# The last stretch of a mixture-of-experts layer: where sums are stored, who loads the last rows, and where the last x tiles are put

## The edit

The stores of the sums of tiles 16 to 19 are issued ahead of GpSimd's wait for the routed rows. SyncE loads only the first four `hT` tiles of the second part; ScalarE issues the other eight, each behind the split of an earlier tile. The x tiles 28 to 31 are put into the four `made` tiles (which held routed products until they were stored) and not into `sums` again, so no load of x waits for a store of the second part, and SyncE issues the 12 last stores behind all its loads. `combine` follows `draw` by three tiles and not four.

```diff
-    RING, OUTS, WAYS, SUMS, STAGES, LAG, ACCS, BEHIND = 4, 4, Plan.WAYS, Plan.SUMS, 3, 4, 5, 7
+    RING, OUTS, WAYS, SUMS, STAGES, LAG, ACCS = 4, 4, Plan.WAYS, Plan.SUMS, 3, 3, 5
+    LATE = tiles - RING
+        def total(t):
+            return sums[t % SUMS] if t < LATE else made[t - LATE][:, :]
 # SyncE
                 def load_sum(t):
-                    if t - SUMS >= FIRST:
-                        sp.wait_ge(last_out[t % SUMS], 16 * sums_stored(t % SUMS, FIRST, t))
-                    elif t >= SUMS:
+                    if t >= SUMS:
                         sp.wait_ge(sum_out[t % SUMS], 16 * sums_stored(t % SUMS, 0, t))
+                def load_late(t):
+                    slot = t - LATE
+                    sp.wait_ge(rows_out[slot], 16 * (rows_stored(PARTS - 1, slot) + 1))
+                    sp.dma_start(total(t), one(x_t, t)).then_inc(late_in[slot], 16)
-                for t in range(FIRST, tiles):
-                    load_shared(SHARED + t - FIRST, t)
-                    load_sum(t)
-                    if t - BEHIND >= FIRST:
-                        store_last(t - BEHIND)
-                for t in range(tiles - BEHIND, tiles):
+                for t in range(FIRST, LATE):
+                    if t < FIRST + RING:
+                        load_shared(SHARED + t - FIRST, t)
+                    load_sum(t)
+                for t in range(LATE, tiles):
+                    load_late(t)
+                for t in range(FIRST, tiles):
                     store_last(t)
 # GpSimd
                 for t in range(tiles):
+                    if t == FIRST:
+                        for done in range(FIRST - WAYS, FIRST):
+                            store_sum(done)
                     if t in (0, FIRST):
                         for slot, st in enumerate(rows_out):
                             pool.wait_ge(st, 16 * (rows_stored(part, slot) + 1))
-                    if t >= WAYS and t - WAYS < FIRST:
+                    if WAYS <= t < FIRST:
                         store_sum(t - WAYS)
 # ScalarE
+                def load_shared(g, t):
+                    act.wait_ge(low, g + 1)
+                    act.dma_start(src[g % RING][:, :], one(hT, t).rearrange("p c n -> p (c n)")).then_inc(src_in[g % RING], 16)
-                for g in range(SHARED + 1, SHARED + tiles - FIRST):
-                    high_shared(g)
+                for t in range(FIRST + 1, tiles):
+                    high_shared(SHARED + t - FIRST)
+                    if t + RING - 1 < tiles:
+                        load_shared(SHARED + t + RING - 1 - FIRST, t + RING - 1)
 # VectorE: draw(t) waits for late_in[t - LATE] from tile 28 on; draw and combine work on total(t)
```

More of the change, by code:

```diff
@@ L2467, in experts @@
     COMBINED_BY = {4 + t * (ROUTED_TILES[1] - 4) // FIRST: t for t in range(FIRST)}
-    assert len(COMBINED_BY) == FIRST
+    LATE = tiles - RING
+    assert len(COMBINED_BY) == FIRST and FIRST + SUMS == LATE
     parts = ("high", "low")
@@ L2499, in experts @@
         sum_in, sum_out = [sem(f"sum_in{i}") for i in range(SUMS)], plan.sum_out
+        late_in = [sem(f"late_in{i}") for i in range(RING)]
         last_out = [sem(f"last_out{i}") for i in range(SUMS)]
@@ L2538, in load_sum @@
                 def load_sum(t):
-                    if t - SUMS >= FIRST:
-                        sp.wait_ge(last_out[t % SUMS], 16 * sums_stored(t % SUMS, FIRST, t))
-                    elif t >= SUMS:
+                    if t >= SUMS:
                         sp.wait_ge(sum_out[t % SUMS], 16 * sums_stored(t % SUMS, 0, t))
                     source = shared_t if t < FIRST else x_t
-                    sp.dma_start(sums[t % SUMS], one(source, t)).then_inc(sum_in[t % SUMS], 16)
+                    sp.dma_start(total(t), one(source, t)).then_inc(sum_in[t % SUMS], 16)
+                def load_late(t):
+                    slot = t - LATE
+                    sp.wait_ge(rows_out[slot], 16 * (rows_stored(PARTS - 1, slot) + 1))
+                    sp.dma_start(total(t), one(x_t, t)).then_inc(late_in[slot], 16)
                 def load_part(t):
@@ L2552, in store_last @@
                     sp.wait_ge(summed, t + 1)
-                    sp.dma_start(one(y_t, t), sums[t % SUMS]).then_inc(last_out[t % SUMS], 16)
+                    sp.dma_start(one(y_t, t), total(t)).then_inc(last_out[t % SUMS], 16)
                 for t in range(FIRST):
@@ L2738, in draw @@
                     g = SHARED + t - FIRST
-                    dve.wait_ge(sum_in[t % SUMS], 16 * (t // SUMS + 1))
+                    if t < LATE:
+                        dve.wait_ge(sum_in[t % SUMS], 16 * (t // SUMS + 1))
+                    else:
+                        dve.wait_ge(late_in[t - LATE], 16)
                     dve.wait_ge(multiplied, g + 3)
-                    dve.tensor_tensor(sums[t % SUMS], out_ps[g % OUTS][:, :], sums[t % SUMS], ALU.add).then_inc(drawn, 1)
+                    dve.tensor_tensor(total(t), out_ps[g % OUTS][:, :], total(t), ALU.add).then_inc(drawn, 1)
                 def combine(t):
@@ L2748, in combine @@
                     dve.wait_ge(plan.gathered[t % WAYS], 16 * TOP * (t // WAYS + 1))
-                    dve.scalar_tensor_tensor(sums[t % SUMS], fetched(t, 0), plan.weight[:, 0, t:t + 1], sums[t % SUMS],
+                    dve.scalar_tensor_tensor(total(t), fetched(t, 0), plan.weight[:, 0, t:t + 1], total(t),
                                              ALU.mult, ALU.add).then_inc(weighted, 1)
                     dve.wait_ge(weighted, t + 1)
-                    dve.scalar_tensor_tensor(sums[t % SUMS], fetched(t, 1), plan.weight[:, 1, t:t + 1], sums[t % SUMS],
+                    dve.scalar_tensor_tensor(total(t), fetched(t, 1), plan.weight[:, 1, t:t + 1], total(t),
                                              ALU.mult, ALU.add).then_inc(summed, 1)
```

## The program it belongs to

```python
fx = x.reshape(S, Cx)                                     # 4096 x 512, layer-normed
shared_out = _swiglu(fx @ w_shared_in) @ w_shared_out
probs = jax.nn.softmax(fx @ w_gate + gate_bias, axis=-1)
top_val, top_idx = jax.lax.top_k(probs, K)                # K = 2 of E = 8 experts
wdense = jnp.zeros((S, E)).at[jnp.arange(S)[:, None], top_idx].add(top_val)
hid = _swiglu(fx @ w1_shared)
for e in range(E):
    routed_out = routed_out + wdense[:, e:e + 1] * (hid @ w2[e])
x = x + shared_out + routed_out
```

## Baseline

| what | before |
|---|---|
| time of the three runs, median | 3945.95 us |
| the profiled execution's own time | 3949.41 us |
| its span | 3947.6 us |
| last routed product copied out | 3883.85 us into the span |
| TensorE busy, 3880 to 3900 | 17.64 of 20 us, clock 1.00 of full speed |
| TensorE busy, 3900 to 3920 | 14.05 of 20 us, clock 0.83 |
| TensorE busy, 3920 to 3940 | 10.51 of 20 us, clock 0.88 |
| DMA traffic in the same three windows | 176, 303 and 260 GB/s |
| DMA traffic, 3820 to 3840 | 406 GB/s |
| one gather on GpSimd (two per tile) | 0.99 us to issue, 4.3 us median to landing |
| loads of `hT`, issue to landing, median | 4.6 us |

### One profiled run, no edit

One profiled execution on the slowest core, in us unless ns is written; L12 is line 12 of the kernel. 1 busy time (PEld: TensorE's weight loads), 2 busy tenths in 40 slices (PEclk: granted clock), 3 DMA queues, 4 the chain that ended last, 5 costly groups with the idle time before them and its releaser, 6 DMA issues. The chain is left out here.

```text
span 3947.6 us, 63765 instructions
## 1 busy us (share of the span) xinstructions
PE 3813.9 (97%) x19160; PEld 2546.1 (64%) x19161; DVE 2409.6 (61%) x6222; ACT 1442.7 (37%) x1793; POOL 1486.7 (38%) x842
## 2 busy tenths in 40 slices
PE   8999999999998999999999999999999999988997
PEld 6888888888877444444444444444444777766885
DVE  6444444444457688878888888888887533424245
ACT  3111121132233454545555455544554312113332
POOL 1000000000013766776666766667764122220033
PEclk9999999999999999999999999999999999998999
DMA  4001000145554322222211222222202343328587
GB/s 155 32 32 32 32 32 32 60 168 180 189 180 166 85 56 57 53 56 56 45 35 37 56 56 57 56 57 53 56 20 83 123 146 111 106 95 275 165 306 277
DMA packets 224707, 381.84 MB, mean 97 GB/s; under 512 B 17544, under 2 KB 102056, under 8 KB 224428
## 3 DMA queue, kind: packets, MB, share of 16 engines
q1 hardware_dynamic: 197196, 309.73, 27.1%
q0 software_dynamic: 13120, 43.00, 2.9%
q10 hardware_dynamic: 14112, 25.70, 1.7%
HBM read 229.71 MB, written 148.66 MB: 96 GB/s over the span
## 5 line engine op out<-in xcount | busy, mean ns | idle before, releaser
L1096 DVE CUSTOM_DVE_ANT_0 xf_unread<-xa_mx_ps,mask_q 128x402 bf16<-128x402 f32 x1984 | 1034.0, 573 | 293.9 <-PE xa_mx_ps L1089 157.0
L1712 ACT ACTIVATE probs<-xa_scores 128x1024 f32<-128x1024 f32 (+1 forms) x416 | 417.6, 1024 | 417.4 <-PE xa_scores L1586 412.1
L1712 ACT ACTIVATE xa_probs<-xa_scores 128x1024 f32<-128x1024 f32 (+1 forms) x416 | 417.3, 1024 | 399.8 <-PE xa_scores L1586 399.8
L1586 PE MATMUL xa_scores<-mask_t,ident_b 128*128 128x512 bf16 (+1 forms) x1664 | 549.6, 388 | 0.0
L1547 POOL TENSOR_TENSOR xa_sums<-xa_sums,probs 128x1024 f32<-128x1024 f32 x220 | 519.7, 2383 | 18.1 <-POOL xa_sums L1547 14.5
L1547 POOL TENSOR_TENSOR xa_sums<-xa_sums,xa_probs 128x1024 f32<-128x1024 f32 x220 | 519.6, 2382 | 18.2 <-POOL xa_sums L1547 15.6
L1089 PE MATMUL xa_mx_ps<-xa_kp,queries 96*128 96x402 f32 x1024 | 364.2, 417 | 1.5
L1089 PE MATMUL xa_mx_ps<-xf_kp,queries 96*128 96x402 f32 x960 | 340.9, 417 | 0.0
L1580 PE MATMUL xa_scores<-queries,xf_kp 97*128 97x512 f32 (+1 forms) x832 | 284.4, 423 | 15.8 <-ACTq L1734 8.2
L1089 PEld LDWEIGHTS xa_mx_ps<-xa_kp,queries 96*128 96x128 f32 x1024 | 181.7, 189 | 174.1 <-DVE xf_maxima L1096 113.5
L1580 PE MATMUL xa_scores<-queries,xa_kp 97*128 97x512 f32 (+1 forms) x832 | 285.3, 424 | 1.8 <-ACT probs L1712 1.8
(11 more groups left out here) (394 smaller groups left out, 7396.7 us busy)
## 6 DMA issues: line engine op xcount, KB each, us to landing
ex_src<-sorted_in SPq DMA_DIRECT2D x78, 256.0 KB, 2.7
sorted_out<-ex_made ACTq DMA_DIRECT2D x78, 256.0 KB, 2.5
queries<-qT_high SPq DMA_DIRECT2D x30, 512.0 KB
xf_kp<-kT_high SPq DMA_DIRECT2D x16, 800.5 KB, 12.2
xa_kp<-kT_high SPq DMA_DIRECT2D x16, 800.5 KB
rows<-in_ctx SPq DMA_DIRECT2D x16, 768.0 KB, 4.9
values<-cxl_v SPq DMA_DIRECT2D x48, 256.0 KB
kT_high<-cxl_kT_high SPq DMA_DIRECT2D x12, 768.0 KB, 4.0
```

The source lines that it names most:

```text
L1096: return dve.tensor_tensor_reduce(out=unread[slot % 2][:, :], in0=scores[:, 0:MKEYS], in1=mask_q[:, half * QB + qt, MFIRST[kb]:MFIRST[kb] ...
L1586: last = pe.matmul(scores[pr][0:keys, jj, :], ident_b[0:keys, 0:keys], mask_t[0:keys, kt, queries], start=False, stop=True)
L1712: act.activation(prob[ring][pr][0:keys, :, :], scores[pr][0:keys, :, :], ACT.Exp, scale=SCALE).then_inc(exped, 1)
```

## Expected

A chain of transfers was taken to bound the end, then VectorE's pace: first combine near 3898, eight tiles to 3922, three combines to 3926.5, last store to 3931, crowding to 3933.5, or 3932 us on the median; range 3926 to 3940.

## On the chip

The kernel needs nearly the same time, 0.44% less.

The changed kernel takes 3927.48 us, the median of 18 runs (3919.04 to 3939.6), against 3945.31 us for the kernel before (18 runs, 3937.77 to 3953.03). The ratio is 0.9956, with a 95% interval of 0.9950 to 0.9963: a gain of 17.4 us (0.0044 x 3945.31), between 14.6 and 19.7.

The account below looks back on a forecast made before the run.

Parts of the forecast that it names:

- That the kernel gets faster, and by how much: Whole kernel: a gain of some 14 us, to 3932 us on the median; chance 0.68 of faster by over 0.3%.
- from the last routed product to the end of the first gathered tile's sum: Start of the end stage: two issues of 0.99 us and some 4.3 us of transfer, its combine ending near 3898.
- the next eight tiles: End stage on VectorE: eight more tiles at 3.0 us each, reaching 3922.
- the last three sums: End stage on VectorE: three bare combines of 1.5 us each, reaching 3926.5.
- the last store: Very end of the kernel: some 4 us more after the last combine, reaching about 3931.
- the allowance: End stage: 2 to 3 us added for crowded transfers, roughly 13 MB after 3889, giving an end near 3933.5.
- Which waits go: SyncE's queue at the end: late stores hold x loads (25.1 us) and hT loads behind them (ScalarE idles 31.3 us).
- What is left as the bound: End stage after the change: VectorE's pace remains, 2.9 us a tile, about 3.0 with gaps.
- That the stores would not disturb the last routed tiles: Last routed tiles: the forecast counted on no starving of TensorE by the early stores and x loads.
- its slower side: Last routed tiles: stores and x loads meet the rows' transfers, TensorE starves, end at about 3955; chance of slower 0.04.

## Looking back

### Why the prediction was right, and which step of it was not

**The main cause.** The change takes out waits in which a load is queued behind a store that isn't done. They come in two groups, and each holds about half of what the end stage gains. The stores of sums 16 to 19 stood behind gathers that wait for the last routed rows; with those four stores moved ahead and nothing else changed, the end stage went from 63.1 to 54.6 us. The x tiles 28 to 31 waited for stores of the second part, and those stores stood among the loads on SyncE, where they waited for their sums; adding to the early stores the `made` places for these tiles, the last stores behind all loads and the shorter lag, with the hT loads left on SyncE, brought 54.6 down to 45.2 us, and the lag is some 1.6 us of that. The whole change has 46.5 us. The timed runs agree: 7 us (2.4 to 11) for the early stores, 17.4 (14.6 to 19.7) for the whole. How much of the second group is the `made` places and how much the order of the stores stays open, as no run has one without the other.

**That the kernel gets faster, and by how much.** The forecast was a gain of some 14 us, 3932 us with a range of 3926 to 3940; measured were 3927.48 us and a gain of 17.4 us (14.6 to 19.7). The direction and the range held. The forecast of the end stage was 49 us (3884.5 to 3933.5), of which 2 to 3 us were an allowance for crowded transfers; it takes 46.5 us. Term by term, in us: from the last routed product to the end of the first gathered tile's sum, 13.5 forecast and 13.8 measured; the next eight tiles, 24 and 24.2; the last three sums, 4.5 and 6.0; the last store, 4 and 2.5; the allowance, 2 to 3 and nothing. So the allowance is the term that was mis-sized as such. Gathers did land later (5.1 us median in place of 4.3), but the gathers of the following tiles were issued meanwhile, and the delay shows once, as 1.5 us of VectorE's waiting for the last gather. That the rest comes out at 46.5 us to the tenth is luck: 1.5 us too little for the last sums and 1.5 us too much for the last store cancel.

**Which waits go.** The step read the chain as late stores, then x loads, then hT loads behind them on SyncE. In the main this was right: ScalarE's waits for hT went from 31.3 us to none. Two lines were misread on the way. The step had the first late store run only from 3901.88; that is the transfer of the fourth, and the first was issued at 3892.51. And it put all 25.1 us of SyncE's waiting on the late stores; the fifth of those waits, some 3.6 us (from the end of an hT issue at 3909.44 to the x load at 3913.01), is for a store of the second part, as are 11.2 us more on the other places, so the second group was larger than it said. The step gave no price to the parts, and one of the three that it named as removing the chain adds nothing to the other two: with the hT loads put back on SyncE and all else changed, the stage took 45.2 us, no more than the whole change. Alone it took the stage to 57.6 us, and the timed runs could not tell that gain from none (0.9991, 0.9982 to 1.0001).

**What is left as the bound.** The step said that VectorE's pace remains, 3.0 us a tile. The pace is there (from the first combine at 3882.99 to that of tile 28 at 3907.21 in the trace after, 24.2 us for eight tiles), but it is not what sets the end: with one addition less for each of the 12 tiles, 9 us less on VectorE, the stage took 45.9 us in place of 46.5, and the time from the first gather to the last went from 30.9 to 30.6. This step failed. The bound is GpSimd: 24 gathers start between 3877.14 and 3908.01, one each 1.34 us (30.87 / 23), or 2.7 us a tile. From the last routed product, 6.4 us to the first gather, 30.9 us of issuing, 5.1 us for the last to land, 1.6 us of additions and 2.5 us to the end are 46.5 us. The forecast came close since two engines ran at almost the same pace, 3.0 and 2.7 us a tile, so that either sum gives nearly the same end. How near shows in VectorE's wait for the last gather, 1.5 us: no kernel was run with less work on GpSimd, but it could not gain much more than that before VectorE's pace took over (an estimate from the one trace).

**That the stores would not disturb the last routed tiles.** The forecast named as its slower side that early stores and x loads meet the routed rows' transfers. From the first to the last copy of a routed product the traces show 248.2, 250.1 and 248.3 us in the three kernels with late stores, and 250.4, 251.0, 248.2, 249.5 and 250.3 us in the five with early ones: means of 248.9 and 249.9. If there is a cost it is near 1 us, and these single profiles don't settle it.

**What a gather costs on GpSimd.** The last gather is shown on GpSimd for 0.95 us, and its rows landed 5.07 us after its start, while GpSimd went on from one gather to the next after 1.34 us in the mean. So the transfer's time counts once, at the end, and GpSimd's part counts 24 times. In "Perfetto Trace Analysis", section "DMA Instruction — SWDGE (GPSIMD)", the Trainium skill says that the profile's end of a DMA issued by GpSimd is the end of descriptor generation and not of the data's movement. The trace agrees, with 0.95 us shown and 5.07 us to landing.

### What to carry to other kernels

In a queue that issues loads and stores in one order, follow each wait to what stands behind it, and price it by how late that comes: with the early stores put back late in the changed kernel, SyncE waited 24.9 us for them and VectorE lost 5.1 us for want of x. Compare such costs over a stretch that the same event opens: by the end stage the late stores cost 8.5 us in one kernel and 3.9 in the other, from the first gather to the last 6.7 and 7.0. Places that have fallen free elsewhere (here four tiles whose last store is waited for anyway), with all stores behind all loads, break a chain of store, load, store; with them in place another engine for the loads brought nothing (46.5 and 45.2 us). And before naming the engine that bounds what is left, add up the issuing time of every engine, gathers with the gaps between them too. Two engines at 2.7 and 3.0 us a tile can't be told apart by a sum; taking work from one of them tells.

### What the runs showed of the hardware that was not expected

The store of the last routed product, the same 256 KB transfer in each kernel, sets when the gathers may begin, and its time varied. From its issue to the first gather went 5.60, 3.36 and 3.72 us in the three kernels with late stores (the kernel before, hT loads on ScalarE alone, stores late again), and 6.42, 4.40, 4.98, 6.23 and 6.24 us in the five with early ones (the whole change, early stores alone, hT loads on SyncE again, lag of four, one addition less). The means are 4.2 and 5.7 us, so the early stores, which bring x loads with them, may pay back some 1.5 us here; one profile of each kernel is little to go by, and the ranges overlap. The transfer itself took 2.60 us with the hT loads alone on ScalarE, 2.96 with the stores late, 4.22 with the hT loads on SyncE again and 5.65 in the whole change, while the core's DMA engines moved 161, 119, 268 and 380 GB/s in the 3 us from its issue. Traffic isn't all of it: in the kernel before it took 4.85 us at 171 GB/s, and why stays open. The Trainium skill, in "DMA: Bandwidth & Descriptors", section "Anatomy of one DMA — SWDGE (gpsimd) path", fits about 2.0 us and bytes / 436e3 to a DMA issued by GpSimd; for 262,144 bytes that would be an estimate of 2.6 us. The shortest of these stores, 2.60 us, comes out the same, though ScalarE issues it and not GpSimd; the longest took 3 us more.

GpSimd leaves 0.30 us between two gathers even when nothing is waited for, and now and then a gather takes 1.1 to 1.3 us and not 0.95. In the whole change the profile puts 19 of these gaps, 5.8 us, down to no wait at all:

```profile
POOL ex_w_in L2608 <- DMA sorted_out<-ex_made: 11.3, 1, 11.3
POOL ex_w_in L2608 <- issue: 5.8, 19, 0.3
POOL ex_w_in L2608 <- DVE ex_acc L2773: 1.4, 3, 0.7
POOL ex_w_in L2608 <- DVE ex_w_in L2773: 0.3, 1, 0.3
```

These are the waits of GpSimd from 3876 to the end: after the 11.3 us for the routed rows, it waits for VectorE only 1.7 us in all, and three of those four waits are as short as its usual gap, 0.30 us.
